# A four-layer transformer on one core: the third feed-forward's chunks in turn with the other half's second and third attention

**Profile.** One profiled execution on the slowest core, in us unless ns is written; L12 is line 12 of the kernel. 1 busy time (PEld: TensorE's weight loads), 2 busy tenths in 40 slices (PEclk: granted clock), 3 DMA queues, 4 the chain that ended last, 5 costly groups with the idle time before them and its releaser, 6 DMA issues.

```text
span 826.2 us, 12114 instructions
## 1 busy us (share of the span) xinstructions
PE 722.3 (87%) x4740; PEld 495.9 (60%) x4740; DVE 455.7 (55%) x1390; ACT 284.0 (34%) x510; POOL 65.5 (8%) x84
## 2 busy tenths in 40 slices
PE   4589998999576968679999988889999999999997
PEld 2587676566334533335656655565766867767776
DVE  5467676247586573556677566566544353353431
ACT  1357676431220341312221221326233343333422
POOL 3300010040330000011000000000000000000000
PEclk9659999899678975556999976559999999999999
DMA  4540030500000003000000203000002001100000
GB/s 118 128 101 2 1 121 26 204 1 0 0 1 0 1 0 153 0 1 0 1 1 23 54 2 77 1 2 1 0 2 79 24 1 29 75 1 1 1 13 13
DMA packets 11719, 26.01 MB, mean 31 GB/s; under 512 B 784, under 2 KB 10128, under 8 KB 10640
## 3 DMA queue, kind: packets, MB, share of 16 engines
q1 hardware_dynamic: 10848, 24.46, 9.3%
q10 hardware_dynamic: 816, 0.79, 0.4%
HBM read 18.32 MB, written 0.52 MB: 23 GB/s over the span
## 4 chain that ended last, share of the span: by engine, by line
PE 56%; DVE 11%; ACT 3%; POOL 2%; issue 2%; DVEq 0%; ACTq 0%
PE bank L840 56%; POOL W_scratch L630 1%; POOL RS L587 1%; DVE arena L1786 1%; DVE X L1405 0%; DVE hidden L1769 0%; ACT XT L665 0%; DVE st L1599 0%; DVE W_scratch L1909 0%; DVE W_scratch L1334 0%; DVE W_scratch L1882 0%; DVE W_scratch L1879 0%; DVE W_scratch L1337 0%; DVE arena L1909 0%; DVE W_scratch L1837 0%
## 5 line engine op out<-in xcount | busy, mean ns | idle before, releaser
L665 ACT ACTIVATE hidden<-bank,small 128x512 f32<-128x512 f32 x154 | 104.9, 687 | 151.6 <-PE bank L840 151.6
L840 PEld LDWEIGHTS bank<-arena,hidden 128*128 128x128 f32 x1024 | 118.7, 193 | 12.0 <-issue 12.0
L840 PE MATMUL bank<-arena 128*128 128x512 f32 x256 | 122.6, 614 | 0.1
L840 PE MATMUL bank<-arena,hidden 128*128 128x128 f32 x1024 | 118.6, 275 | 0.0
L840 PE MATMUL bank<-XT,W_scratch 128*128 128x512 f32 x200 | 104.7, 667 | 1.0 <-DVE W_scratch L1891 0.7
L1975 DVE SCALAR_TENSOR_TENSOR W_scratch<-bank,comb,W_scratch 128x128 f32<-128x128 f32 x128 | 36.0, 345 | 105.7 <-PE bank L840 105.7
L587 POOL TENSOR_TENSOR RS<-VE,mhalf 128x4 f32<-128x4 f32 (+2 forms) x25 | 29.6, 1184 | 684.3 <-DVE VE L1604 335.1
L840 PEld LDWEIGHTS bank<-W_scratch,hidden 128*128 128x128 f32 x560 | 69.6, 197 | 23.1 <-issue 22.9
L665 ACT ACTIVATE gated<-bank 128x512 f32<-128x512 f32 x62 | 36.4, 596 | 119.1 <-PE bank L840 119.0
L840 PE MATMUL bank<-W_scratch,hidden 128*128 128x128 f32 x560 | 70.3, 281 | 7.5 <-DVE hidden L1769 7.4
L840 PEld LDWEIGHTS bank<-arena 128*128 128x128 f32 x256 | 46.0, 194 | 43.3 <-issue 41.9
(11 more groups left out here) (230 smaller groups left out, 970.5 us busy)
## 6 DMA issues: line engine op xcount, KB each, us to landing
arena<-w_dram SPq DMA_DIRECT2D x4, 2048.0 KB, 7.9
W_scratch<-w_dram SPq DMA_DIRECT2D x1, 3072.0 KB, 10.1
W_scratch<-w_dram SPq DMA_DIRECT2D x1, 1536.0 KB, 6.7
k<-W_scratch SPq DMA_DIRECT2D x12, 128.0 KB
q<-W_scratch SPq DMA_DIRECT2D x12, 128.0 KB
W_scratch<-w_dram SPq DMA_DIRECT2D x1, 1344.0 KB, 9.6
small<-small_dram SPq DMA_DIRECT2D x1, 1312.5 KB, 14.0
q<-hidden SPq DMA_DIRECT2D x6, 128.0 KB
```

The lines of the kernel that those rows point to most:

```text
L665: act.activation(dst, src, func, **kw).then_inc(act_drained, 1)
L840: return pe.matmul(dst, lhsT, rhs, start=start, stop=stop, is_transpose=turn or None, skip_group_check=True)
```

**Old kernel.**

| what | value |
|---|---|
| median of three executions | 824.89 us |
| the profiled execution | 828.24 us, span 826.2 us |
| TensorE matmul busy | 722.3 us (87%) |
| VectorE busy | 455.7 us (55%) |
| ScalarE busy | 284.0 us (34%) |
| TensorE's mean granted clock | 0.859 |
| chain that ended last | TensorE 56%, VectorE 11%, ScalarE 3%, GpSimd 2% of the span |

**Computes.**

```python
# second attention (att2): mLSTM, 4 heads of 32
log_d = where(tril, (cs - cs.T)[1:, 1:] + ig.T, neg)
m = max(log_d, axis=-1)
c = q @ (k.T / sqrt(dh)) * exp(log_d - m)
n = maximum(sum(c, axis=-1), exp(-m))
h = c / (n + eps) @ v                     # then an RMS norm by head
# third feed-forward (ffn2): 8 experts of 256, the best 2 weighted
h1, h3 = x @ w1[e].T, x @ w3[e].T
y = silu(h1) * h3 @ w2[e].T
out = sum(expert_w[:, e] * y)
# third attention (att3): retention, 16 heads of 8
q, k = xpos(x @ W_Q), xpos(ctx @ W_K)
ret = (q @ k.T * decay_mask) @ (ctx @ W_V)   # then a norm by head
out = (silu(x @ g_w + g_b) * ret) @ out_w + out_b
```

**Change tried.** The bodies of the second feed-forward, the third feed-forward and the second and third attention are cut into small steps (`u0`: a chunk; `y0`: an expert's output; `sc0g0`, `val0g0`, `out0`, `off0`, `diag0`, `ret0`, `tok0`: pieces of an attention; `n0`, `m0`, `rn0`, `p0`: stages of a norm or projection). Half 0's chunks of the third feed-forward stand in turn with half 1's second attention, half 1's chunks with half 0's third attention. The attentions get rings "v" (drained by VectorE) and "t" (drained by ScalarE) with semaphores of their own, on banks 4 and 5; ring "o" of the expert outputs has bank 6 alone there, and "s" bank 7. A turn now waits for whichever ring used its bank before.

```diff
+def ffn_steps(name, hf, beside):
+    C = CHUNKS[name]
+    out = []
+    for k in range(EXPERTS[name] * C):
+        e = k // C
+        out += [(f"u{k}", name, hf)]
+        if e and k % C == C - 1:
+            out += [(f"y{e - 1}", name, hf)]
+        out += beside.get(k, [])
+    return out + [(f"y{EXPERTS[name] - 1}", name, hf), ("last", name, hf)]
+
+def of(name, hf, words):
+    return [(w, name, hf) for w in words.split()]
...
+    out += of("att2", 0, "out1 mv1") + of("att2", 1, "em cols") + of("att2", 0, "m0") + of("att2", 1, "rows0")
+    out += of("att2", 0, "m1 m2") + of("att2", 1, "rows1") + of("att2", 0, "m3 m4 m5 n0 n1 n2")
+    out += of("att2", 1, "rows2") + of("att2", 0, "n3") + of("att2", 1, "rows3") + of("ffn2", 0, "head")
+    out += ffn_steps("ffn2", 0, {
+        0: of("att2", 1, "sc0g0"), 1: of("att2", 1, "sc1g0"), 2: of("att2", 1, "val0g0"), 3: of("att2", 1, "val1g0"),
+        4: of("att2", 1, "out0 mv0 sc0g1"), 5: of("att2", 1, "sc1g1"), 6: of("att2", 1, "val0g1"),
+        7: of("att2", 1, "val1g1"), 8: of("att2", 1, "out1 mv1 m0"), 9: of("att3", 0, "k"),
+        10: of("att2", 1, "m1 m2") + of("att3", 0, "v"), 11: of("att2", 1, "m3 m4"), 12: of("att2", 1, "m5 n0"),
+        13: of("att2", 1, "n1 n2"), 14: of("att2", 1, "n3") + of("ffn2", 1, "head")})
...
+    first = {0: of("ffn2", 0, "n0 n1"), 1: of("ffn2", 0, "n2"), 2: of("ffn2", 0, "n3") + of("att3", 0, "head"),
+             5: of("att3", 0, "gate")}
+    for k in range(8):
+        first[8 + k] = of("att3", 0, f"off{k} diag{2 * k} diag{2 * k + 1}" + (f" ret{k - 1}" if k else "") +
+                          (f" tok{k // 2 - 1}" if k % 2 == 0 and k else ""))
+    out += ffn_steps("ffn2", 1, first)
+    out += of("att3", 0, "ret7 tok3") + of("att3", 1, "k v") + of("ffn2", 1, "n0 n1 n2")
+    out += of("att3", 0, "rn0 rn1") + of("ffn2", 1, "n3") + of("att3", 1, "head gate")
+    out += of("att3", 0, "rn2 rn3 rn4 rn5 rn6 rn7 proj p0 p1 p2 p3 p4")
...
-    rings = {"a": [0, 1], "d": [2, 3], "s": [4, 5, 7], "o": [6], "p": [3]}
+    rings = {"a": [0, 1], "d": [2, 3], "s": [4, 5, 7], "o": [6], "p": [3], "v": [4], "t": [5]}
...
+        if (part, name, hf) == ("head", "ffn1", 1):
+            rings.update({"s": [7], "v": [4, 5], "o": [6]})
+        if (part, name, hf) == ("k", "att3", 0):
+            rings.update({"v": [4], "t": [5]})
+        if (part, name, hf) == ("k", "att3", 1):
+            rings.update({"v": [4, 2, 3], "t": [5, 0, 1]})
...
-            def bank(turn, drained):
-                if turn.free:
-                    pe.wait_ge(drained, turn.free)
+            def bank(turn):
+                if turn.before:
+                    ring, n = turn.before
+                    pe.wait_ge(DRAINED[ring], n)
                 return BANK[turn.bank]
```

More of the change, by code:

```diff
@@ L63, with moe_steps @@
 NARENA = 3 * 32 * P
[L65 to L70, removed]
-    special = {
[11 rows of a table removed]
+def ffn_steps(name, hf, beside):
[10 more added lines that the diff above has]
+    return [(w, name, hf) for w in words.split()]
+def moe_steps():
+    special = {
         ("moe0", 0): [("body1", "moe0", 0), ("tail", "att3", 1), ("body2", "moe0", 0), ("head", "moe0", 1)],
     }
-    out = [("head",) + segments[0]]
+    segments = [(f"moe{l}", hf) for l in range(L3) for hf in range(2)]
+    out = []
     for k, seg in enumerate(segments):
-        before = segments[k - 1] if k else None
-        after = segments[k + 1] if k + 1 < len(segments) else None
         if seg in special:
@@ L96, in steps_of @@
             continue
[L97 to L104, removed]
+        out += [("tail",) + segments[k - 1], ("body1",) + seg]
+        if k + 1 < len(segments):
+            out += [("head",) + segments[k + 1]]
         out += [("body2",) + seg]
@@ L172, in use @@
         count[ring] += 1
-        turns[(name, hf if half is None else half, ring) + label] = Turn(bank, count[ring], last.get((ring, bank), 0))
-        last[ring, bank] = count[ring]
+        turns[(name, hf if half is None else half, ring) + label] = Turn(bank, count[ring], last.get(bank))
+        last[bank] = ring, count[ring]
         return turns[(name, hf if half is None else half, ring) + label]
@@ L217, in plan @@
         if name in ("ffn1", "ffn2"):
+            C = CHUNKS[name]
             if part == "head":
                 use("a", "xt"), use("d", "logits")
[L220 to L252, removed]
+            if part[0] == "u":
+                use("a", "gate", *divmod(int(part[1:]), C)), use("d", "up", *divmod(int(part[1:]), C))
@@ new lines, in plan @@
+            if part[0] == "y":
+                use("o", "y", int(part[1:]))
+        if name == "att2":
+            if part == "head":
+                use("s", "xt"), use("v", "gates")
+            if part == "cols":
+                use("v", "cols")
+            if part[:4] == "rows":
+                use("v", "rows", int(part[4:]))
+            if part[:2] == "sc":
+                for h in range(2):
+                    use("v", "scores", 2 * int(part[4]) + h, int(part[2]))
+            if part[:5] == "val0g":
+                use("s", "outT", int(part[5]))
+            if part[:3] == "out":
+                use("v", "out", int(part[3]))
@@ new lines, in plan @@
+        if name == "att3":
+            if part == "k":
+                use("v", "k"), use("v", "ks")
+            if part == "v":
+                use("t", "v")
+            if part == "head":
+                use("t", "xt"), use("v", "q"), use("v", "qs"), use("v", "gate")
+            if part[:3] == "off":
+                use("t", "off", int(part[3:]))
+            if part[:4] == "diag":
+                use("v", "diag", int(part[4:]))
+            if part[:3] == "ret" and int(part[3:]) % 2 == 0:
+                use("s", "outT", int(part[3:]) // 2)
+            if part[:3] == "tok":
+                use("v", "out", int(part[3:]))
+            if part == "proj" or (part == "tail" and hf == 1):
+                use("t", "yt"), use("v", "proj")
@@ L442, in build @@
         retsq = scr(5632, T, H, HD)
-        y3 = spare(3584, T, D)
+        y3 = [spare(0, T, D), spare(3584, T, D)]
+        off3 = [spare(1024 + 512 * s, 4, P) for s in range(2)]
+        mu3, v3, r3 = (spare(3072 + 64 * s, T * H) for s in range(3))
         Z = [[scr(512 * (2 * s + hf), T, D) for hf in range(2)] for s in range(2)]
@@ L754, in _ @@
                     act.activation(sc1, sc1, ACT.Exp, scale=HD ** -0.5).then_inc(expd1, 1)
-                if name in ("ffn1", "ffn2"):
-                    if (part, name) == ("head", "ffn1"):
-                        weights(name)
[L759 to L770, removed]
-                    act.wait_ge(dve_drained, at["d", "gates"].drained)
+                if (part, name) == ("head", "ffn1"):
+                    weights(name)
+                if name in ("ffn1", "ffn2") and part[0] == "u":
+                    k, C = int(part[1:]), CHUNKS[name]
+                    if k >= 2:
+                        act.wait_ge(dve_drained, at[("d", "up") + divmod(k - 2, C)].drained)
+                    drain(at[("a", "gate") + divmod(k, C)], gated[:, k % 2, :], ACT.Silu)
+                    if (name, k) == ("ffn2", 0):
+                        weights(name)
+                if name == "att2" and part == "flog":
+                    act.wait_ge(side_drained, at["v", "gates"].drained)
                     act.activation(row[1], grow[32:32 + MH, :], ACT.Abs).then_inc(astep, 1)
@@ L795, in _ @@
-                if name == "att3" and part == "head":
+                if name == "att2" and part == "em":
+                    act.wait_ge(emarg_ready, seen(emarg_ready))
+                    act.activation(row[0], row[0], ACT.Exp, scale=-1.0).then_inc(em_ready, 1)
+                if name == "att2" and part[:4] == "rows":
+                    h = int(part[4])
+                    act.wait_ge(dexp_in, seen(dexp_in))
+                    act.activation(decay[h], decay[h], ACT.Exp).then_inc(dexp_ready, 1)
@@ L815, in _ @@
+                if name == "att3" and (part == "proj" or (part == "tail" and hf == 1)):
+                    carried(at["t", "yt"], turned[:, hf, :])
                 if name[:3] == "moe":
@@ L919, in blocks_turned @@
                     last = mm(b_[:, k * P:(k + 1) * P], src[:, k * P:(k + 1) * P], ident, start=(k == 0), stop=True, turn=True)
-                last.then_inc(out_filled, 1)
-            def clear(turn, drained):
-                mm(bank(turn, drained), zeros[:, 0:P], zeros[:, :], start=True)
+                last.then_inc(filled, 1)
             pe.wait_ge(small_loaded, 16)
@@ L972, in biases @@
                             b, h = divmod(n, H)
-                            s_ = bank(at["s", "scores", n], score_drained)
+                            s_ = bank(at["s", "scores", n])
                             mm(s_[:, 0:P], relD[hf][:, b, h, :], ident, start=True, turn=True)
@@ L1195, in _ @@
-                if name == "att3" and part[:4] == "body":
```

(200 more changed lines are left out.)

528 lines of the change are left out of this document (166 added, 362 removed), and 14 rows, old and new, of tables (out, special).

**Outcome.** Run time went up by 4.4%.

The kernel after the change takes 859.19 us (median of four executions, 857.33 to 862.33) where the kernel before took 825.52 us in the same comparison: a ratio of 1.0439, with a 95% interval from 1.0402 to 1.0477. It is 34 us slower. The profiled execution took 857.33 us, with a span of 855.2 us.

The account below looks back on a forecast made before the run. The prediction took TensorE as already full in the feed-forward, leaving only attention's low clock and waits to win. Terms -7 + 10 - 5 gave about -2 us, hence 823 us, range 797 to 845.

Parts of the forecast that it names:

- the second attention: Stretch before the third feed-forward shrinks from 39 to 20 us; 8 us work plus 4 waits return inside: saves 7 us.
- the third: Third attention: groups inside the feed-forward cost 18 us plus 8 waits, other half's head 24 alone; 40 become 50 us.
- its second half: Second half's groups in the third attention lose the retention norms beside them and gain some 5 us.
- the sum: Second attention -7, third attention +10, second half's groups -5: about -2 us for the whole kernel.
- Feed-forward without holes: Third feed-forward: TensorE busy 46.31 of 47 and 45.70 of 48 us, so interleaving finds no holes to fill.
- two uncovered chains: First half's own normalisations before the feed-forward, within 20 us; other half's third-attention head behind it, about 24 us.
- The fear of a feed-forward at half clock: Strongest slower case: mixed small and large matmuls leave the feed-forward at half clock, near 845 us; slower by over 1%: 0.28.

**Why the prediction was wrong.**

The prediction was 823 us, no change to speak of, in a range up to 845; the kernel takes 859.19 us where 825.52 us was measured before. In the terms of its sum, the second attention was to gain 7 us and lost 7.5, the third was to lose 10 and lost 27.7, its second half was to gain 5 and gained 5.6, and 3.3 us came in two stretches ahead of these that the sum left out.

**The main cause.** The new order leaves norms and heads with too little beside them, and TensorE waits for VectorE. These are the waits of TensorE in the kernel after, from 338 to 581 us (total us, times, longest):

```profile
PE bank L877 <- DVE XN L1627: 18.5, 4, 6.8
PE bank L877 <- DVE arena L1572: 8.7, 1, 8.7
PE bank L877 <- ACT hidden L721: 7.3, 9, 0.8
PE bank L877 <- DVE arena L1891: 5.6, 4, 1.4
PE bank L877 <- DVE W_scratch L1891: 4.9, 5, 1.5
```

The first is the layer norm ahead of a stage (5.89, 3.54, 2.31 and 6.77 us), the second the retention norm ahead of the projection (a wait that a copy would have kept for most of its length, as told below): 27.2 us together. In the kernel before, the matmuls that need these norms have no wait ahead of them (the last row is the one behind the retention norm):

```profile
375.71 1.06 PE L840 MATMUL bank<-small,XN 128*128 128x128 f32 x4
...
424.05 0.60 PE L840 MATMUL bank<-small,XN 128*128 128x128 f32 x4
...
448.57 0.60 PE L840 MATMUL bank<-small,XN 128*128 128x128 f32 x4
...
494.46 0.60 PE L840 MATMUL bank<-small,XN 128*128 128x128 f32 x4
...
534.21 1.11 PE L840 MATMUL bank<-small,arena 128*128 128x128 f32 x4
```

Its longest groups of waits from 340 to 553 us are these:

```profile
PE bank L840 <- DVE W_scratch L1909: 3.9, 4, 1.8
PE bank L840 <- ACT hidden L811: 3.8, 5, 0.8
PE bank L840 <- DVE W_scratch L1855: 3.4, 2, 2.0
```

All waits of TensorE between these marks, the shorter groups too, add up to 56.8 us after and 27.7 before. That difference of 29 us is nearly the 30 us by which the stretch from half 0's last transposes of the second attention to the end of the third grew.

With both attentions put back into the old order, in the new kernel's own steps, the time fell from 1.0439 to 1.0170 of the kernel before: 2.7%, 22 us, of which the third attention alone made 17 us. With the third attention back, the waits for layer norms were 11.8 us and the one for the retention norm was gone; with both back, 0.8 us were left:

```profile
PE bank L883 <- DVE XN L1633: 11.8, 3, 5.9
```

```profile
PE bank L882 <- DVE XN L1632: 0.8, 1, 0.8
```

The 22 us are not the norms' alone. In the old order the third attention's groups also have three banks for their scores instead of one, and moving the score blocks apart inside the mixture won 7 us by itself. With the score blocks apart and a second bank given to the expert outputs and to the third attention's head, the new order takes 844.81 us (ratio 1.0261); the old order with such banks takes 828.35 (1.0076). So 1.85%, 15 us, are the order's when the banks are relieved, and the waits for norms stay at 27.3 us in that mixed kernel. That the norms, and not something else in the order, make these 15 us is read from the waits; no run covered a norm and left the rest of the order as it was.

The 14 us that stay with both attentions put back have two parts. The second banks took 8 us of them (to 1.0076); in that kernel the waits for the two norms are 1.9 us:

```profile
PE bank L886 <- DVE XN L1636: 1.3, 2, 0.8
...
PE bank L886 <- DVE arena L1581: 0.6, 1, 0.6
```

Where the last 6 us lie is open. The second half of the second feed-forward is a candidate: an expert's output is gathered there before the norm stage that follows it in the list, the wait for the norm is 2.37 us instead of 0.97, and that half takes 40.2 to 43.8 us in the seven kernels with these steps where it took 37.5. That reading was not tried by itself.

**Feed-forward without holes: right.** The prediction said that the interleaving has nothing to fill, since TensorE was busy for 46.31 of 47 us there. After the change it is busy for 62.00 of 70 us: the attention's waits came along with its work.

**The step that failed: norms that the sum put at nothing.** The sum counted two uncovered chains, one inside the 20 us ahead of the feed-forward and one in the 24 us behind it. Three more became uncovered: the norm ahead of the feed-forward's second head (3.54 us), the one ahead of the third attention's first head (2.31 us), and the retention norm with the projection. It also left out the lower clock behind them.

**The second attention: the wrong sign.** The stretch between half 0's last transposes and the feed-forward was to shrink from 39 to 20 us, and shrank to 23.9. But 12 us were to return inside the feed-forward's first half, 8 of matmuls and 4 of waits, and 22.7 did (47.1 to 69.8 us). The 8 us of matmuls were right: the attention's rows there take 7.6 us from start to start. What was missing is the next head, which once came behind the last expert without a wait and now has the second attention's norm ahead of it. TensorE idles 3.54 us before 418.83, and behind it the granted clock is at its lower level, 1.2 GHz: a chunk of the feed-forward takes 3.76 us at 422.36 where one takes 1.88 at full clock. About 4 us more are the third attention's k and v, which now stand in this half. So -7 us became +7.5. Putting this attention back, with k and v, gave 5 us.

**The third attention: right in kind, too small.** Its groups were to cost 26 us inside the feed-forward's second half, 18 of matmuls and 8 of waits on one score bank, and that half grew by 37.1 us. The waits for scores and their transposes are 12.2 us, and moving them behind other matmuls won 7 us. The rest is the lower clock behind some of these waits, and the head of half 0 at half clock and on a single bank behind a wait of 2.31 us. That head now stands behind three chunks where it stood behind eight; a later place was not tried. The bare gap behind the feed-forward was foreseen at 24 us and is 29.4. The wait of 8.65 us in it ends with the retention norm, but the scores also need q, which DMA is still copying when that wait is almost over (windows of 1 us, columns as in the table by stage; the last two are the DMA share and GB/s):

```profile
543.00:544.00 1.00, 0.00 (x0) 0.00 (x0) 0.86 (x5) 0.00 (x0) 0.00 (x0) 0.50 0.37 86
544.00:545.00 1.00, 0.00 (x0) 0.00 (x0) 0.97 (x2) 0.00 (x0) 0.00 (x0) 0.50 0.04 10
545.00:546.00 1.00, 0.54 (x3) 0.54 (x4) 0.41 (x1) 0.00 (x0) 0.00 (x0) 0.50 0.00 0
```

From 519.88 to the end of the copies are some 24 to 25 us, as foreseen for the head. The retention norm and the projection, put in ahead of the first scores at 549.27, added the other 5. The gain in half 1's groups was foreseen at 5 us and is 5.6.

Before the second of two score blocks that share a bank, TensorE waits 0.83 to 1.40 us in each group. The Trainium skill, in Perfetto Trace Analysis, Identifying Performance Opportunities, says that the same gap repeating on the engine that should be saturated can mean too little room in PSUM for the next tile. A run agrees: with other matmuls moved between the two score blocks, these waits fell from 9.0 to 3.4 us (0.89 and four of 0.62).

**The fear of a feed-forward at half clock was not what happened.** The mixed stretches have a granted clock of 0.84 to 0.94. The lower clock shows behind the waits for norms and for two chunks among the groups (3.51 us at 492.50 and 3.16 at 507.12, where others take 1.98), but not all through the mixture.

**Two readings that were too simple.** One was that single banks make half of the loss inside the mixture. Moving the score blocks apart won 7 us, and with second banks as well the new order won 15 us of 36: less than half, but no small part. The other was that the gap behind the feed-forward is free space. With four of the eight groups moved into it the kernel took 852.51 us, only 8 us less, since VectorE empties those groups in the same queue in which it runs the norms.

**What to carry to other kernels.**

In this kernel two independent halves that took turns hid each other's norms. With one half's attention put beside the other's feed-forward, both were used up when the stage changed. Before interleaving, list each chain that ends in a norm or head, and name the matmuls that will stand beside it afterwards: here the answer was "too few" or "none", five times. Work that is moved beside an engine that is already full can win back only the lower clock and the waits that it had. Rings split by purpose had one bank each where the shared ring had two; second banks were worth 8 us here.

**What was not expected of the hardware.**

The same short wait can cost the clock or not. Before the second attention's gates, TensorE waits the same 2.37 us for the norm in the profiles of all seven kernels with the new steps. Behind it the clock was kept in three and lost in four. In the kernel after, the four gate rows behind it took 3.32 us, and in the run with only the score order changed, which has the same code there, 1.88 us:

```profile
277.93 1.12 PE L877 MATMUL bank<-small,XN 128*128 128x128 f32 x4 [2.37 <-DVE XN L1627]
...
281.50 3.32 PE L877 MATMUL bank<-CT,small 128*64 128x512 f32 x4
```

```profile
278.88 0.66 PE L877 MATMUL bank<-small,XN 128*128 128x128 f32 x4 [2.37 <-DVE XN L1627]
...
281.13 1.88 PE L877 MATMUL bank<-CT,small 128*64 128x512 f32 x4
```

From the end of the wait to the next chunk of the feed-forward it is 6.8 us in the one and 4.1 us in the other. So one profile of such a stretch can be almost 3 us off another from the clock alone.
